# A three-layer token tower: maxima, token operands and fills moved between stages and engines

**Profile.** One profiled execution on the slowest core, in us unless ns is written; L12 is line 12 of the kernel. 1 busy time (PEld: TensorE's weight loads), 2 busy tenths in 40 slices (PEclk: granted clock), 3 DMA queues, 4 the chain that ended last, 5 costly groups with the idle time before them and its releaser, 6 DMA issues.

```text
span 579.2 us, 7998 instructions
## 1 busy us (share of the span) xinstructions
PE 487.5 (84%) x2588; PEld 332.2 (57%) x2588; DVE 354.0 (61%) x708; ACT 258.3 (45%) x473; POOL 71.5 (12%) x86
## 2 busy tenths in 40 slices
PE   3677589999987689999986689999986669997795
PEld 2466264566765564465765564465765545544584
DVE  3975957774753488865743488865743477742523
ACT  1601046666432247666441247666441225685251
POOL 3813500000010040000100040000100040000200
PEclk9888577999999999999999799999999887999798
DMA  8205330300260014300450014300350022300001
GB/s 239 115 1 68 41 55 3 57 3 1 55 74 1 0 49 66 35 1 7 65 56 0 0 46 67 35 1 4 66 57 0 0 63 39 49 2 1 1 1 36
DMA packets 14835, 21.11 MB, mean 36 GB/s; under 512 B 3168, under 2 KB 7136, under 8 KB 14816
## 3 DMA queue, kind: packets, MB, share of 16 engines
q1 hardware_dynamic: 14816, 20.87, 20.7%
HBM read 5.92 MB, written 2.10 MB: 14 GB/s over the span
## 4 chain that ended last, share of the span: by engine, by line
issue 42%; PE 33%; DVE 11%; POOL 5%; DMA 3%; ACT 2%; SPq 2%; DVEq 1%; POOLq 0%
PE bank L1223 10%; PE bank L1214 8%; PE bank L980 4%; PE bank L1034 3%; DVE hot L812 3%; PE bank L1047 2%; DVE sel_h L574 2%; POOL rstd L358 2%; POOL w_l L369 2%; PE bank L961 2%; DMA probs<-in_woT_dram 1%; POOL h L378 1%; PE bank L943 1%; PE bank L865 1%; PE bank L1198 1%
## 5 line engine op out<-in xcount | busy, mean ns | idle before, releaser
L660 DVE TENSOR_REDUCE row_max<-bank 128x1 f32<-128x512 f32 x256 | 165.0, 684 | 107.0 <-PE bank L980 106.5
L480 ACT ACTIVATE probs<-bank 128x512 f32<-128x512 f32 x256 | 137.7, 600 | 81.6 <-PE bank L1034 80.8
L980 PE MATMUL bank<-k_stack,q_stack 80*128 80x512 f32 x256 | 112.2, 454 | 16.1 <-DVE row_max L660 6.8
L1034 PE MATMUL bank<-q_stack,k_stack 98*128 98x512 f32 x256 | 102.5, 440 | 0.8 <-DMA q_stack<-neg_max_l 0.7
L1223 PE MATMUL bank<-w_h,hot 128*128 128x272 f32 x256 | 59.0, 305 | 31.0 <-DVE hot L812 30.9
L1034 PEld LDWEIGHTS bank<-q_stack,k_stack 98*128 98x128 f32 x256 | 47.6, 197 | 60.6 <-ACT probs L480 34.0
L980 PEld LDWEIGHTS bank<-k_stack,q_stack 80*128 80x128 f32 x256 | 52.6, 208 | 38.7 <-DVE row_max L660 18.7
L1047 PE MATMUL bank<-probs,v_ext 128*32 128x512 f32 x512 | 69.9, 619 | 0.7 <-ACT probs L480 0.7
L1223 PEld LDWEIGHTS bank<-w_h,hot 128*128 128x128 f32 x256 | 44.6, 197 | 40.1 <-issue 38.1
L517 ACT ACTIVATE hot<-probs 128x512 fp32r<-128x512 f32 x32 | 20.2, 632 | 72.6 <-PE bank L1223 72.4
L358 POOL TENSOR_TENSOR rstd<-var_eps,minus_half 128x2 f32<-128x2 f32 (+1 forms) x12 | 9.8, 819 | 285.8 <-DVE var_eps L611 285.8
(11 more groups left out here) (173 smaller groups left out, 798.5 us busy)
## 6 DMA issues: line engine op xcount, KB each, us to landing
k_stack<-qk_h SPq DMA_DIRECT2D x32, 128.0 KB, 4.2
q_stack<-qk_h SPq DMA_DIRECT2D x32, 128.0 KB, 5.1
k_stack<-qk_l SPq DMA_DIRECT2D x16, 128.0 KB, 3.8
q_stack<-qk_l SPq DMA_DIRECT2D x16, 128.0 KB, 5.4
out_dram<-h SPq DMA_DIRECT2D x16, 128.0 KB, 1.7
probs<-in_idx_dram SPq DMA_DIRECT2D x5, 256.0 KB, 3.2
probs<-in_wqkvT_dram SPq DMA_DIRECT2D x1, 768.0 KB, 6.6
probs<-in_w2T_dram SPq DMA_DIRECT2D x1, 768.0 KB, 8.5
```

The source lines that it names most:

```text
L480: act.activation(probs_ring[:, s % PROBS, i, :], bank[scoresT_bank(n)], ACT.Exp, scale=float(HD) ** -0.5).then_inc(S["exped"], 1)
L660: dve.reduce_max(row_max[:, g % 2, at:at + 1], bank[max_bank(n, first)], axis=AX.X)\
L980: pe.matmul(bank[max_bank(n, first)], q_stack[0:80, g % SLOTS, at + P * i:at + P * (i + 1)], k_stack[0:80, g % SLOTS, at:at + T], start=Tr ...
L1034: pe.matmul(bank[scoresT_bank(n)], k_stack[0:STK, g % SLOTS, T * i + P * kb:T * i + P * (kb + 1)], q_stack[0:STK, g % SLOTS, T * i:T * (i ...
```

**Starting point.**

| | before |
|---|---|
| median of 3 runs | 576.81 us |
| lowest, highest | 576.48, 582.93 us |
| profiled execution, its time | 581.52 us |
| profiled execution, its span | 579.2 us |
| TensorE busy | 487.5 us (84%) |
| VectorE busy | 354.0 us (61%) |
| ScalarE busy | 258.3 us (45%) |
| GpSimd busy | 71.5 us (12%) |
| mean granted TensorE clock | 0.934 |

**Task.**

```python
def _L0_tok_ref(idx, v, Wk, Wq, Wv):
    e = jax.nn.one_hot(idx, Vn, dtype=jnp.float32)
    pos = jnp.arange(Tn)
    rel = jnp.clip(pos[:, None] - pos[None, :], 0)
    pos_embd = jnp.tril(v[rel, 0])
    layer_one = jnp.einsum('ts,bsv->btv', pos_embd, e)
    K = layer_one @ Wk.T
    Q = e @ Wq.T
    attention = jnp.einsum('btv,bsv->bts', Q, K)
    masked_attention = jnp.where(causal, attention, 0.0)
    return jnp.einsum('bts,bsv->btv', masked_attention, e @ Wv.T) + 0.001
...
    scores = jnp.einsum('bnhd,bmhd->bhnm', q, k) / jnp.sqrt(jnp.float32(HEAD_DIM))
    attn = jax.nn.softmax(scores, axis=-1)
...
    m1 = (even[:, :4, :, None] * odd[:, :4, None, :]).reshape(Bx, Hx, Dx)
    m2 = (even[:, 4:, :, None] * odd[:, 4:, None, :]).reshape(Bx, Dx, Hx)
    h = jnp.einsum('bsd,hd->bsh', x, W1) + scale * jnp.einsum('bsd,bhd->bsh', x, m1) + b1
    h = jax.nn.gelu(h, approximate=False)
    out = jnp.einsum('bsh,oh->bso', h, W2) + scale * jnp.einsum('bsh,boh->bso', h, m2) + b2
...
h = _L0_tok_ref(x, L0_tok_v, L0_tok_Wk, L0_tok_Wq, L0_tok_Wv)
h = h + _L0_attn_ref(_layernorm(h, axis=-1), L0_attn_qkv_w, L0_attn_qkv_b, L0_attn_out_w, L0_attn_out_b)
h = h + _L0_ffn_ref(_layernorm(h, axis=-1), L0_ffn_W1, L0_ffn_b1, L0_ffn_W2, L0_ffn_b2, L0_ffn_scale)
```

**Change tried.** Five things change together.

- In the FFN with a next sequence, `hidden_low` stands ahead of the maxima of its chunk, and 20 score blocks are taken instead of 16: three in each of the chunks 0 to 3 and two in each of the chunks 4 to 6, with two more ahead of the sums. The high parts of the hidden chunks get a ring of three buffers (`RING_H`).
- The token operands of the sequence after the next are made at the end of a body, beside the last low-rank product and four score blocks, instead of at the head of the next body. The last pass of the loop makes them too, from the ids of the first sequence again, and nothing uses them.
- The prologue makes the token operands of the second sequence between the value products and the score blocks, and spreads the third and fourth q and k product over the first score blocks. Its own `mixT` is made ahead of `ev`.
- ScalarE fills `q_stack` and `k_stack` instead of GpSimd. GpSimd sets the small constants ahead of the weight splits.
- GpSimd splits the FFN weights once the one-hot rows of the second sequence are made, no longer once the values are made, and VectorE makes those rows ahead of `qk_low` and `values`.

```diff
 SLOTS = 3
 MG = GH * NT
+FFN_MAX = MG + 4
 LEAD = MG + 8
-ONE_BANK = 10
-EARLY = MG + 2
+ONE_BANK = 12
...
-RING = 2
+RING_H, RING_L = 3, 2
 LR = 80
...
-        hidT = [cut(hot, 0, RING, T), cut(hot, 1024, RING, T)]
+        hidT = [cut(hot, 0, RING_H, T), cut(hot, RING_H * T, RING_L, T)]
...
         QG, EV, MIX = (0, 1, 0, 1), (0, 1, 2, 3), (2, 3)
-        ATT_FIRST, TOK_FIRST = (0, 1, 2, 3), (0, 1)
...
-            if n < MG:
-                return 4 + n % 3 if first else 5 if n < ONE_BANK else 4 + n % 2
+            if n < MG and first:
+                return 4 + n % 3
+            if n < FFN_MAX:
+                return 5 if n < ONE_BANK else 4 + n % 2
             return 5 + n % 2 if n < LEAD else 3 + n % 3
...
+            pool.memset(v_ext[:, :, :, HD:VW], 0.0).then_inc(v_set, 1)
+            pool.wait_ge(v_set, 1)
+            pool.memset(v_ext[:, :, :, HD:HD + 1], 1.0).then_inc(v_set, 1)
+            for c in range(2):
+                pool.memset(f32(sel1[c][:, :]), 0.0).then_inc(sel_zeroed, 1)
+                pool.memset(f32(sel2[c][:, :]), 0.0).then_inc(sel_zeroed, 1)
+                pool.memset(f32(w2[c][:, :, D:WX]), 0.0).then_inc(ffn_set, 1)
             for n, (dst, at, width, load) in enumerate(SPLITS):
...
-            for c in range(2):
-                pool.memset(f32(sel1[c][:, :]), 0.0).then_inc(sel_zeroed, 1)
-                pool.memset(f32(sel2[c][:, :]), 0.0).then_inc(sel_zeroed, 1)
-                pool.memset(f32(w2[c][:, :, D:WX]), 0.0).then_inc(ffn_set, 1)
-            pool.memset(f32(q_stack[0:MAXROW, :, :]), 0.0).then_inc(stacks_set, 1)
-            pool.memset(f32(k_stack[0:STK, :, :]), 1.0).then_inc(stacks_set, 1)
             pool.wait_ge(small_loaded, 16 * 6)
...
-            first("v_made", NT)
+            seq_waits(pool, 0, 1)("hot_made", NT)
...
+            act.wait_ge(consts, 4)
+            act.activation(q_stack[0:MAXROW, :, :].rearrange("p s n -> p (s n)"),
+                           iota_free[0:MAXROW, 0:1].broadcast_to([MAXROW, SLOTS * GH * T]), ACT.Copy)\
+                .then_inc(stacks_set, 1)
             for j in range(ND):
                 act.wait_ge(g_made, j + 1)
                 act.activation(g_mat[0][:, j, :], bank[j][:, 0:D], ACT.Copy).then_inc(g_split_h, 1)
...
                     for part in range(2):
                         wait("qg_sum", 2 * j + part + 1)
                         act.activation(qgT[part][:, j, :], bank[QG[2 * j + part]], ACT.Copy).then_inc(S["qg_made"], 1)
+            def tok_values(wait):
                 for i in range(NT):
                     wait("ev_sum", i + 1)
                     act.activation(ev[:, i, :, :], bank[EV[i]], ACT.Copy).then_inc(S["ev_made"], 1)
-            def mix_high(wait, j):
+            def mix_high(wait, j, banks=MIX):
                 wait("mix_sum", j + 1)
-                act.activation(mixT[0][:, j, :], bank[MIX[j]], ACT.Copy).then_inc(S["mix_h"], 1)
+                act.activation(mixT[0][:, j, :], bank[banks[j]], ACT.Copy).then_inc(S["mix_h"], 1)
             def tok_turned_high(wait, j):
                 wait("tok_turned", j + 1)
@@ -445,9 +453,13 @@
                     act.wait_ge(stack_in[g], b * 96 + 96)
             first = seq_waits(act, 0)
-            tok_operands(first)
+            tok_queries(first)
...
+            tok_values(first)
+            act.activation(k_stack[0:STK, :, :].rearrange("p s n -> p (s n)"),
+                           minus_half[0:STK, 0:1].broadcast_to([STK, SLOTS * GH * T]), ACT.Copy, scale=-2.0)\
+                .then_inc(stacks_set, 1)
             act.wait_ge(ffn_loaded, 16 * 4)
...
                 qk_high(first, n)
+            tok_queries(seq_waits(act, 0, 1))
+            tok_values(seq_waits(act, 0, 1))
             first_used(0)
             for n in range(2, 4):
                 qk_high(first, n)
+            for j in range(ND):
+                mix_high(seq_waits(act, 0, 1), j, MIX_FIRST)
             max_high(first, 0)
...
                 act.wait_ge(ffn_l, 4)
-                if more:
-                    tok_operands(wait_next)
-                    for j in range(ND):
-                        mix_high(wait_next, j)
                 for s in range(STEPS):
                     g, kb = s // NT, s % NT
...
                 def hidden_high(k):
-                    if k >= RING:
-                        wait("hid_used", k - RING + 1)
+                    if k >= RING_H:
+                        wait("hid_used", k - RING_H + 1)
                     act.wait_ge(S["gelu_made"], b * NH + k + 1)
...
                     act.activation(table_switch[:, 0:1], minus_half[:, 0:1], ACT.Exp)
                     first_used(b + 1)
+                    qk_high(wait_next, 2)
                     max_high(wait_next, 0)
-                    qk_high(wait_next, 2)
...
                     qk_high(wait_next, 3)
+                    tok_queries(seq_waits(act, b, 2))
+                    tok_values(seq_waits(act, b, 2))
+                    for j in range(ND):
+                        mix_high(seq_waits(act, b, 2), j)
             with act.Fori(0, B - 1) as b:
...
                     .then_inc(split_l, 1)
-            for n in range(len(SPLITS)):
+            for n in range(3):
...
-            def mix_low(wait, j):
+            def selections():
+                dve.wait_ge(sel_zeroed, 4)
...
                 mix_low(first, j)
+            weight_low(3)
...
                 tok_turned_low(first, j)
+            dve.wait_ge(idx_in, 32)
+            for j in range(ND):
+                one_hotT(j)
+            for i in range(NT):
+                one_hot(i, 1)
             dve.wait_ge(small_loaded, 16 * 6)
             dve.wait_ge(v_set, 1)
             for n in (0, 1):
...
-            dve.wait_ge(idx_in, 32)
-            for j in range(ND):
-                one_hotT(j)
-            for i in range(NT):
-                one_hot(i, 1)
             for n in range(MG):
-                if n in (10, 11):
-                    qk_low(first, n - 8)
                 max_of(first, n, True)
             max_low(first, 0)
-            for n in range(MG, EARLY):
+            for j in range(ND):
+                mix_low(seq_waits(dve, 0, 1), j, MIX_FIRST)
+            for n in (2, 3):
...
                 dve.wait_ge(ffn_l, 4)
-                for n in range(EARLY, NG * MG):
+                for n in range(LEAD, NG * MG):
                     max_of(wait, n)
-                    if more and LEAD - 2 <= n < LEAD:
...
                     wait("hid_h", k + 1)
-                    if k >= RING:
-                        wait("hid_used", k - RING + 1)
-                    dve.tensor_tensor(hidT[1][:, k % RING, :], gelu[:, k % GELUS, :], f32(hidT[0][:, k % RING, :]),
+                    if k >= RING_L:
+                        wait("hid_used", k - RING_L + 1)
+                    dve.tensor_tensor(hidT[1][:, k % RING_L, :], gelu[:, k % GELUS, :], f32(hidT[0][:, k % RING_H, :]),
                                       ALU.subtract).then_inc(S["hid_l"], 1)
-                if more:
-                    max_of(wait_next, 0)
-                hidden_low(0)
-                for k in range(1, NH):
+                for k in range(NH):
+                    hidden_low(k)
                     if more:
-                        for n in (2 * k - 1, 2 * k):
+                        for n in (range(3 * k, 3 * k + 3) if k < 4 else range(4 + 2 * k, 6 + 2 * k) if k < NH - 1 else ()):
                             max_of(wait_next, n)
-                    hidden_low(k)
-                if more:
-                    max_of(wait_next, MG - 1)
                 for i in range(NT):
+                    if more and i < 2:
+                        max_of(wait_next, FFN_MAX - 2 + i)
                     wait("sum_done", i + 1)
...
                     dve.tensor_tensor(h[:, i, :], bank[SUM[i]][:, 0:D], h[:, i, :], ALU.add)\
                         .then_inc(S["sum_added"], 1)
                 if more:
+                    max_low(wait_next, 0)
                     dve.wait_ge(idx_in, b * 16 + 48)
                     for j in range(ND):
                         one_hotT(j)
-                    max_low(wait_next, 0)
-                    max_of(wait_next, MG)
                     qk_low(wait_next, 2)
...
                 if more:
-                    max_of(wait_next, MG + 1)
+                    max_of(wait_next, FFN_MAX)
                     qk_low(wait_next, 3)
+                    max_of(wait_next, FFN_MAX + 1)
                 for half in range(2):
+                    if more and half:
+                        max_of(wait_next, FFN_MAX + 2)
                     wait("sum_added", 2 * half + 2)
...
                         .then_inc(S["out_made"], 1)
+                if more:
+                    max_of(wait_next, LEAD - 1)
+                    for j in range(ND):
+                        mix_low(seq_waits(dve, b, 2), j)
             with dve.Fori(0, B - 1) as b:
...
-            def mix_product(wait, j):
```

(220 more changed lines are left out.)

5 lines of the change are left out of this document (2 added, 3 removed).

**After the run.** The kernel now needs 8.0% less time.

| | before | after |
|---|---|---|
| median | 579.04 us (4 runs, 576.48 to 582.93) | 532.76 us (4 runs, 532.31 to 534.16) |
| ratio | | 0.920, 95% interval 0.913 to 0.927 |
| span of the profiled execution | 579.2 us | 530.6 us |
| mean granted TensorE clock | 0.934 | 0.967 |

The account below looks back on a forecast made before the run. The prediction took the kernel to be bound, where the change acts, by waits between TensorE and VectorE, not busy time. From 576.8 us it took 22 us (FFNs) and 9 us (prologue), giving about 546 us, between 534 and 560.

Parts of the forecast that it names:

- The main cause: FFN: a hidden chunk's low part stands behind two maxima on VectorE, and the down products wait for it.
- the FFN term: Early chunk from 5.32 to 4.4 us, late from 3.67 to 2.4; 7.5 us per FFN that looks ahead, 22 us in all.
- the prologue: Both VectorE stalls go, tiny cast and one-hot rows; 9 us of 17 counted, since other work fills part of the gap.
- The token operands: End of a body: perhaps 2 us gained twice, some 4 us paid in the last pass for unused operands; nothing in sum.
- The attention stages: Attention of each sequence: order and time stay as they were.
- the forecast of 31 us: Whole kernel: 22 us from the FFNs and 9 us from the prologue, taken off 576.8 us.

**Why the prediction was right in direction and short in size.**

**The main cause, an order of two instructions, was named rightly.** The prediction said that the down products wait for the low part of a hidden chunk, and that this low part stands behind two maxima on VectorE. So it was: in the FFN of the kernel before, the low part stood behind a maximum whose score block TensorE issued just ahead of the down products that need that low part. TensorE so waited for its own score block, the maximum (0.69 us) and the low part (0.68 us) in turn. Swapping the two in the old kernel, with nothing else changed, shortened it from 580.4 to 549.3 us (medians; its runs came in two pairs, near 545 and 554 us) and the three stretches of down products by 33.1 us. Swapping them back in the new kernel cost 27.9 of the 46.3 us that the whole change had won, with three buffers and 20 maxima still there. The third buffer alone was worth 0.0 us (532.77 against 532.76 us).

**The size of the FFN term held, in part by luck.** The prediction took 4.4 us for an early chunk and 2.4 us for a late one; they took 4.38 and 2.70 us. It took the first FFN for all three, 7.5 us each, and forecast 22 us. The first one gained 6.8 us. The second and third down stretches were 2.3 and 1.3 us longer than the first before the change, with granted clocks of 0.91 and 0.95 where the first had 1.00; after the change all three ran at 1.00. So 24.1 us came out, 20.4 us from the chunks and 3.6 us that go with the clock, which the prediction did not count.

**The step that failed is the prologue: 9 us forecast, 17.4 us measured.** The prediction found the two stalls of VectorE there, 10.1 us in a tiny cast beside GpSimd's stack fills and 7.4 us in four one-hot rows beside GpSimd's weight splits. It counted 9 of these 17 us, and it named the moved token operands and TensorE's own chain only as work that fills the gap. For the stalls alone 9 us was not far off: removed one by one in the old kernel they gave 10.8 us. What it put at nothing is the new order of the prologue, to which the other 6.6 us fall, by subtraction and not by a run of its own:

- With the fills on ScalarE alone in the old kernel the first transposed score block came 6.4 us earlier in the profile; the kernel took 579.3 instead of 581.7 us. With the fills moved back to GpSimd the changed kernel took 537.1 instead of 532.8 us, and its first transposed block came 5.0 us later. ScalarE has the room: in the changed kernel its two fills take 5.3 us each and end at 7.4 and 24.2 us, it is back in time for its first copy at 8.3 us, and behind the second fill the next copy that TensorE's chain needs comes at 32.8 us.
- With GpSimd's weight splits alone held back until the one-hot rows were made, the first transposed score block came 4.4 us earlier, and the kernel took 577.3 instead of 581.7 us. The whole length of the stalls did not come back: in the old order the low part of `mixT`, next behind the cast, gained only 5.1 of the 10.1 us, since TensorE finished `mixT` itself only at 22.39 us.
- The remaining 6.6 us (17.4 - 6.4 - 4.4) are put down to the rest of the prologue's new order, read from the traces and not run by itself: the first queries start at 10.91 instead of 12.51 us, the first `mixT` products end at 16.13 instead of 22.39 us, and the second sequence's token products run where TensorE would wait for the stack transfers. From the last of the first 16 maxima to the first transposed block it is 9.0 us instead of 11.8 us. This takes it that the three parts add up; counted with the 5.0 us that the fills are worth in the changed kernel, 8.0 us are left. With no change to the prologue the same block moved by 1.0 us from one profile to another, so none of these parts is known more closely than that.

The Trainium skill, "SBUF — State Buffer", section "Who interferes with whom", says that casts, copies and `tensor_scalar` of VectorE can need a port pair that GpSimd uses too, and that a reduction never does. The traces agree: a cast of four columns took 10.08 us beside the fills and 0.16 us without them, the one-hot `tensor_scalar` took 1.85 us each on average beside the splits and 0.3 us without them, and ten reductions in a row took 6.07 us beside the splits as against 6.05 us without them.

**The token operands were put down as nothing in sum; they brought 5.6 us.** The stretch from the last down product to the next transposed score block went from 15.10, 15.08 and 13.98 us to 12.99, 12.92 and 12.64 us. The prediction gave the first two 2 us each, and they gained 2.1 and 2.2 us. It priced the third one at 4 us more, since it makes operands that nobody uses, and this one got 1.3 us shorter. What stood there before was not cheap either: six score blocks alternating with their maxima, which kept TensorE waiting. This gain is not free, though. With 16 maxima and the low part moved ahead of one of the two in each chunk, a down stretch of the old kernel took 24.5 us; with 20 maxima, all behind the low parts, it took 27.5 us in the changed kernel. So the four more maxima that each FFN took over seem to cost 3.0 us in each. That is 9 us paid in the FFNs for 5.6 us won at the ends of the bodies. Whether 16 maxima with the new prologue would be faster than the changed kernel was not run.

**The attention stages were said to keep their time; the last one got 3.0 us shorter.** Its work is the same. Three busy-time rows show the first 9 to 10 us of the last attention: the kernel before, the kernel before with the order swapped, and the changed kernel (us, busy time of PE, PEld, DVE, ACT, POOL, clock, DMA share, GB/s).

```profile
475.85:485.00 9.15, 9.15 (x25) 5.44 (x25) 5.35 (x9) 4.56 (x8) 1.48 (x3) 0.50 0.61 86
```

```profile
439.17:449.00 9.83, 9.83 (x26) 6.03 (x27) 5.37 (x9) 4.57 (x9) 1.48 (x3) 0.50 0.56 80
```

```profile
430.37:440.00 9.63, 8.67 (x37) 4.30 (x41) 7.26 (x12) 6.81 (x14) 1.50 (x3) 1.00 0.58 82
```

The granted clock is 0.50 (1.2 GHz) in the first two and 1.00 (2.4 GHz) in the third: 25 and 26 matmuls against 37 in about the same time. What went before differs in the same way. In the two older forms TensorE was busy for 9.6 of 14.0 us and 9.9 of 14.0 us with six lone score blocks at the end; with the unused token operands it was busy for 12.0 of 12.6 us, at a clock of 1.00.

```profile
461.87:475.85 13.98, 9.59 (x36) 5.51 (x34) 12.49 (x25) 2.12 (x4) 5.91 (x7) 0.88 0.12 39
```

```profile
417.73:430.37 12.64, 12.01 (x67) 9.33 (x65) 9.17 (x19) 7.25 (x14) 5.92 (x7) 1.00 0.13 43
```

The changed kernel with its fills moved, with two buffers, and with the order undone all have a last attention of 73.5 to 73.7 us; the four forms with the old token stage have 76.3 to 77.4 us. That the unused products are what keeps the clock up is what these rows suggest; they were not taken out by themselves, so this cause stays open.

In the profiled spans the forecast of 31 us falls 17.6 us short of the measured 48.6 us: 8.4 us of the prologue, 5.6 us of the token stage, 3.0 us of the last attention and 2.1 us of the FFN, less 1.5 us that the other stretches took back. Against the median times it is 13.2 us (546 against 532.8 us), mostly since the forecast was counted from 576.8 us and the profiled execution of the kernel before took 581.5 us.

**What to carry to other kernels.**

When one engine serves both a chain that the other engine waits for and side work fed by that other engine, put the chain's instruction first: here the swap of two VectorE instructions was worth 31 us of 580, and a third buffer was worth nothing. A small instruction that lasts as long as a neighbour's long one is a stall and not work: look at what GpSimd does in that time, and move it to an engine with room. Count of such a stall what lies behind the arrival of the next instruction's own inputs, which was 5.1 of 10.1 us here. Then price a new order that makes those inputs earlier as a term of its own, and not as work that fills the gap. A term for work that is only moved needs both sides priced: what the new place costs and what stood, idle or slow, in the old one.

**What the runs showed of the hardware.**

- A short VectorE cast did not get in between two GpSimd fills that followed each other. In the kernel before it began at 16.50 us, within the first fill (16.15 to 21.38 us), and ended at 26.58 us, with the second. The one-hot rows got in one at a time: the longest of the four took 3517 ns beside a GpSimd split that takes 3.48 us.

```profile
16.15 5.23 POOL L351 MEMSET q_stack<- 96x6144 f32 x1
21.32 5.22 POOL L352 MEMSET k_stack<- 98x6144 f32 x1
...
58.51 3.48 POOL L369 TENSOR_TENSOR w_l<-probs,w_h 128x1536 fp32r<-128x1536 f32 x1
```

- The spread from run to run goes with the token stage. The four forms that have the old one spread by 1.3 to 2.1% (576.1 to 588.1 us for the kernel before, 544.9 to 554.4 us with the FFN's order swapped), the four that have the new one by 0.2 to 0.5% (532.3 to 534.2 us for the changed kernel, 560.0 to 562.6 us with its FFN's order undone). In the profiles the old forms have later stretches at a granted clock of 0.50 to 0.9 behind sparse work of TensorE; the changed kernel has a low clock only in its first 80 us and, in the last sequence, from 490 to 495 us and from 525 us on. That the clock makes the spread was not shown by itself.
